# One activation for the squares of a spectrum, and one eviction of a convolution chunk issued earlier

### What is the reference?

```python
# layer 0: x = x + frft(_gn(x)), per channel, order alpha
Y = _frft2d(Xc, alpha, alpha)                      # complex, 256 x 256
out = jnp.concatenate([jnp.abs(Y), jnp.angle(Y) / PI], axis=1)
out = jnp.einsum('oc,bchw->bohw', w, out)          # w is 32 x 64
# layer 1: x = x + conv5x5(_gn(x))
xp = jnp.pad(x, ((0, 0), (0, 0), (p, p), (p, p)), mode='reflect')
out_fft = jnp.einsum('bihw,oihw->bohw', jnp.fft.fft2(xp), w_fft)
```

### What does the change do?

The two Square activations of a channel (real and imaginary part, 128x512 each) become one of 128x1024. The input `trf` is stored as (half, part, column) and is now read in that order; the output `sq` is stored as (part, half, column) and is written through a permuted view, so that the layout of both stays. In the step in which tall part 0's high halves and chunk 47 meet, and again two steps later for tall part 1 and chunk 48, ACT now issues the eviction `rows_out(k, 1)` ahead of `tall_hi(f)`.

```diff
             def squares(m):
                 act.wait_ge(S["y_free"], m + 1)
                 wait(act, "u_done", m - 1)
-                for i in range(2):
-                    ins = A.activation(sq[:, m % 2, i], trf[:, m % 4, :, i, :], ACT.Square)
-                ins.then_inc(S["sq_done"], 1)
+                A.activation(sq[:, m % 2].rearrange("p i j w -> p j i w"), trf[:, m % 4], ACT.Square).then_inc(S["sq_done"], 1)
...
                 if channel(n - 2):
                     squares(n - 2)
+                if chunk_at(n, -2) is not None:
+                    rows_out(chunk_at(n, -2), 1)
                 if tall_at(n, 1) is not None:
                     tall_hi(tall_at(n, 1))
-                if chunk_at(n, -2) is not None:
-                    rows_out(chunk_at(n, -2), 1)
```

### Where does the old version spend its time?

How to read it: one execution, slowest core, us unless ns; L and a number is a source line. 1 busy time by engine, 2 the same in 40 slices (tenths; PEclk the granted TensorE clock), 3 DMA queues, 4 the chain that set the end, 5 groups by cost and what they waited for, 6 DMA issues and landing times.

```text
span 1787.9 us, 24686 instructions
## 1 busy us (share of the span) xinstructions
PE 1674.3 (94%) x8209; PEld 847.5 (47%) x8209; DVE 1321.2 (74%) x1805; ACT 1277.2 (71%) x1755; POOL 1299.3 (73%) x1100
## 2 busy tenths in 40 slices
PE   2889999988998899999999999999999999998999
PEld 1334434444553455555555555555554544443444
DVE  7687878789888999777789999778789844443222
ACT  1488888877888899777778999777778972223431
POOL 1477777767777898878777889878777883335873
PEclk8999999999999999999999999999999999999999
DMA  4122223278764246777743346777632359973431
GB/s 135 43 78 100 89 89 106 84 271 290 268 222 137 94 141 231 247 250 261 273 135 124 124 137 243 257 262 255 232 111 85 117 186 336 353 256 113 140 128 65
DMA packets 224669, 315.85 MB, mean 177 GB/s; under 512 B 17648, under 2 KB 158496, under 8 KB 224544
## 3 DMA queue, kind: packets, MB, share of 16 engines
q1 hardware_dynamic: 224544, 314.28, 51.8%
HBM read 179.11 MB, written 134.74 MB: 176 GB/s over the span
## 4 chain that ended last, share of the span: by engine, by line
PE 68%; DVE 14%; ACT 10%; issue 6%; POOL 2%; DMA 0%; ACTq 0%; SPq 0%; POOLq 0%; DVEq 0%
PE psum L1143 22%; PE psum L1099 12%; PE psum L1088 12%; PE psum L1122 11%; PE psum L1167 7%; ACT L574 3%; ACT Z L549 2%; DVE trf L839 2%; DVE pol L862 2%; PE psum L1110 2%; DVE bst L674 1%; ACT pol L574 1%; DVE Z L833 1%; ACT sq L563 1%; ACT trf L575 1%
## 5 line engine op out<-in xcount | busy, mean ns | idle before, releaser
L1143 PE MATMUL psum<-conv_in,convw 128*128 128x512 f16 x2205 | 497.6, 381 | 11.2 <-DVE Gfull L885 7.2
L1099 PE MATMUL psum<-Grow,split 128*128 128x512 f16 x1536 | 365.5, 389 | 44.0 <-DVE Z L833 36.8
L1143 PEld LDWEIGHTS psum<-conv_in,convw 128*128 128x128 f16 x2205 | 213.1, 97 | 288.5 <-issue 38.4
L449 POOL TENSOR_TENSOR sq<-sq,pol 128x512 f32<-128x512 f32 x128 | 171.2, 1338 | 146.2 <-ACT sq L570 146.2
L1099 PEld LDWEIGHTS psum<-Grow,split 128*128 128x128 f16 x1536 | 150.6, 101 | 237.4 <-issue 71.8
L1122 PE MATMUL psum<-Gcol,Z 128*128 128x254 f16 (+1 forms) x2064 | 259.4, 273 | 0.2 <-issue 0.2
L1088 PE MATMUL psum<-arena,mixw 128*128 128x512 f32 x512 | 240.3, 597 | 12.0 <-issue 11.1
L833 DVE TENSOR_TENSOR Z<-psum,Z 128x1024 f16<-128x1024 f32 x128 | 156.1, 1220 | 124.7 <-ACT Z L549 124.6
L1110 PE MATMUL psum<-Gfull,Z 128*128 128x512 f16 x1008 | 225.8, 381 | 6.7 <-DVE trf L839 5.7
L1122 PEld LDWEIGHTS psum<-Gcol,Z 128*128 128x128 f16 x2064 | 201.4, 98 | 59.8 <-issue 28.0
L412 POOL TENSOR_TENSOR conv_in<-x1t,conv_in 128x520 f16<-128x520 f32 x147 | 198.7, 1380 | 30.1 <-ACT conv_in L587 30.1
(11 more groups left out here) (184 smaller groups left out, 2728.5 us busy)
## 6 DMA issues: line engine op xcount, KB each, us to landing
pol_dram<-pol SPq DMA_DIRECT2D x128, 512.0 KB, 2.9
arena<-pol_dram SPq DMA_DIRECT2D x128, 512.0 KB, 5.4
raw<-x SPq DMA_DIRECT2D x64, 512.0 KB, 4.1
arena<-x SPq DMA_DIRECT2D x128, 256.0 KB, 5.3
x_dram<-arena SPq DMA_DIRECT2D x256, 128.0 KB, 2.7
x1t<-x_dram SPq DMA_DIRECT2D x49, 640.0 KB, 4.9
out<-Gfull SPq DMA_DIRECT2D x196, 128.0 KB, 2.3
raw<-x_dram SPq DMA_DIRECT2D x10, 896.0 KB, 5.1
```

Source lines behind the costliest of these rows:

```text
L449: G.tensor_tensor(sq[:, m % 2, 0], sq[:, m % 2, 1], pol[:, m % 4, :, 0, :], ALU.add).then_inc(S["d_done"], 1)
L1099: ins = T.matmul(psum[:, f, :], split[:, k, xt, f, c, kb, :], Grow[:, gt, kb].rearrange("p i r -> p (i r)"), start=(kb, xt, gt) == terms[0 ...
L1143: ins = T.matmul(psum[:, 5 + n, :], convw[:, b % 2, wt, (0, 2, 1)[n], kx, :], conv_in[:, k % 2, xt, blocks, 4 - kx:4 - kx + W], start=(kx, ...
```

### What were the times without the change?

| | before |
|---|---|
| median time of 3 runs | 1790.62 us |
| the profiled execution's own time | 1789.91 us |
| its span in the profile | 1787.9 us |
| PE busy | 1674.3 us (94%) |
| ACT busy | 1277.2 us (71%) |
| DVE busy | 1321.2 us (74%) |
| POOL busy | 1299.3 us (73%) |
| ACT squares (L563) | 256 of 128x512, 147.0 us in all, 623 ns each |
| PE idle before the first transform (L1099) | 44.0 us, of it 36.8 until the DVE instruction of L833 |
| PE idle before the chunks (L1143) | 11.2 us, of it 7.2 until the DVE instruction of L885 |

### What did the forecast say?

PE was taken to bound most of the kernel, but not where the change acts. Gains of 8.5 + 4 + 1 = 13.5 us, less about 1 us, gave 1790.6 - 12.5 = 1778 us, range 1773 to 1784.

### What happened to the run time?

New time over old: 0.9933, so faster.

The kernel takes 1778.92 us (1778.72 to 1779.91 in 4 runs) against 1791.05 us (1789.93 to 1792.5 in 4 runs) of the kernel before: ratio 0.9933, 95% interval 0.9916 to 0.995: 12.1 us less by the medians, and between 9.0 and 15.0 us by the interval. The profiled execution took 1778.78 us, its span is 1776.8 us.

What follows compares the result with a forecast made beforehand.

Steps and rivals of the forecast that it cites:

- the tail: Chunk 48's matmuls before the tall parts: wait and slow matmuls both go, 5.8 + 2.7 = 8.5 us less.
- the squares: One 128x1024 Square instead of two: 0.11 us less per channel, 4 us in the wide stage, about 1 us in folded channels.
- small waits: A deduction of about 1 us from the summed gain of 13.5 us, with no place given.
- The wait of 5.85 us: In chunk 48 PE waits for DVE's L885, held by chunk 47's eviction behind the tall cast; removing it gives 5.8 us.
- The slow matmuls behind the wait: Chunk 48's 30 matmuls, slow after PE's idle time, take 6.8 us instead of 9.55: 2.7 us less.
- Nearly all of the tail's gain: Of the tail's 8.5 us nearly all reaches the kernel's end, as PE is busy 83.89 of the last 87 us.
- 36 channels x 0.11 = 4: Wide stage: each of 36 channels passes on the full 0.11 us saved on its squares, 4 us in all.
- the loop: Wide stage: ACT and DVE loop of 8.62 us through squares, L839 copy, arctangent, eviction of Z and L833; PE waits 0.46 us.
- The folded channels before the chunks: Only the 20 folded channels before the chunks leave PE some idle time; about 1 us gained there.
- Beside the chunks: Folded channels running alongside the chunks: PE is busy 99.88 of 100, so nothing is gained.
- The way to the other side: Permuted write takes 1.35 us, not 1.04: 0.2 us more in some 60 channels, tail's gain eaten, 1795 us; slower had 0.02.

### Why was the prediction right: the tail nearly exact, the squares too large?

The forecast was 12.5 us less (1778 us): 8.5 from the tail, 4 and 1 from the squares, less 1 for small waits. 12.1 us were measured. **The main cause is that ACT's eviction of a convolution chunk from PSUM no longer stands behind the cast for the first tall part, which waits for POOL: with that order alone the kernel took 1781.85 us against 1790.77 beside it, 8.9 of the 12.1 us.** That the total fits within 0.4 us is in part luck: the tail gave 0.4 us more than its 8.5, the squares alone 3.0 instead of 5, and the 1 us taken off "for small waits", which named no wait, covered half of that.

**The wait of 5.85 us was ACT's order, not work.** The prediction read from the trace that the eviction of chunk 47 could have run at about 1635 us and ran at 1642.83 only because ACT sat 5.97 us in front of the cast ahead of it, waiting for POOL. That held: in the kernel after, the two evictions start at 1632.12 and chunk 48's 45 matmuls run in one piece of 9.91 us, and they do so too in the kernel that has the new order alone.

**The slow matmuls behind the wait were PE's clock.** The prediction put 2.7 us on them. The trace of before gives a granted clock of 0.50 from 1644 to 1648 us, the lower of the two levels (1.2 against 2.4 GHz), right behind 5.85 us of idle time; in the kernel after it is 1.00 there. With the old order and 26 matmuls put into PE's wait, whose values are not used, the clock stayed at 1.00, the 30 matmuls behind it took 6.67 instead of 9.55 us, and the kernel gained 2.3 us by the ratio (0.7 to 3.9). The Trainium skill, "TensorE: Matmul & The Clock Gate", section "What's actually happening", says that the slow clock is the default and that activity releases it; the run with the extra matmuls agrees. The two terms, 5.8 + 2.7 = 8.5 us, compare with 8.91 us between the first matmul of chunk 48 and the first tall one (18.66 us before, 9.75 after).

**Nearly all of the tail's gain was to reach the end.** All of it did: from the first matmul of the tall parts, which follow the last chunk, to the last one it is 129.68 us before and after.

**The squares were to bring 4 us in the wide stage (the first 38 channels) and 1 us behind it.** With the single Square alone the kernel took 1787.7 us, 3.0 us less by the ratio (1.4 to 4.7); that excludes 5 but not 4, and the traces say where the rest stayed. The size of the instruction was nearly right: 1.056 us was measured where 1.04 was estimated, so 0.094 us saved and not 0.11. The term that was mis-sized is "36 channels x 0.11 = 4". From channel 11 to 37 the saving moves PE by 1.56 us in 26 channels, 0.060 us each; over 36 channels that would be 2.2 us. The squares do lie on the loop, as was claimed, but not in every step: cut into eight instructions in the 38 wide channels, at 1.71 us instead of 1.15, they cost the kernel 12.1 us, and from channel 11 to 37 0.34 of each 0.56 us arrived.

**Which steps gave nothing.** Of the 26 steps from channel 11 to 37, 16 got 0.07 to 0.12 us shorter and 10 did not (less than 0.03). In 9 of those 10 the rows put the end of the loop on POOL, not on ACT. DVE's signed angle (L862 before, L860 after) reads two tensors in SBUF, and it starts inside POOL's product of L445. On the timeline of the kernel before:

```profile
206.59 1.23 DVE L833 TENSOR_TENSOR Z<-psum,Z 128x1024 f16<-128x1024 f32 x1 [0.61 <-ACT Z L549]
207.19 1.27 POOL L445 TENSOR_TENSOR pol<-trf,sq 128x512 f32<-128x512 f32 x1
...
207.73 1.27 DVE L862 SCALAR_TENSOR_TENSOR pol<-pol,trf 128x512 f32<-128x512 f32 x1
```

and of the kernel after:

```profile
208.23 1.23 DVE L831 TENSOR_TENSOR Z<-psum,Z 128x1024 f16<-128x1024 f32 x1 [0.52 <-ACT Z L549]
208.93 1.27 POOL L445 TENSOR_TENSOR pol<-trf,sq 128x512 f32<-128x512 f32 x1
...
209.37 1.37 DVE L860 SCALAR_TENSOR_TENSOR pol<-pol,trf 128x512 f32<-128x512 f32 x1
```

DVE's Z instruction is 1.64 us later than in the other trace and POOL's product 1.74, so ACT has gained 0.10 us on POOL. The angle starts with DVE, but ends with POOL: 0.54 us behind the end of POOL's product in both traces (208.46 to 209.00, 210.20 to 210.74). Behind the angle DVE runs the copy that releases the next squares (209.53 and 211.27 us, 1.74 us apart like POOL's product), so the angle's end sets the next step. The angle takes 1.37 instead of 1.27 us, and the 0.10 us are gone. All 9 steps look like this one, in the trace of the full change and in that of the single Square alone: the angle takes 0.07 to 0.12 us longer than in the trace of before and ends 0.54 to 0.55 us behind POOL's product. In the 16 steps with a gain its length stays within 0.03 us. The squares cut into eight try it from the other side: they bring ACT 0.56 us later, and in the step shown here the angle takes 0.70 us instead of 1.27, still ends 0.55 us behind POOL's product, and the step gets no longer. The tenth step without a gain, a long one of 10.94 us at the end of the wide stage, keeps the angle's length; what holds it is open. No run moved POOL's product by itself.

**The folded channels before the chunks were put at 1 us; about 1 us is seen, but not clear of chance.** From channel 37 to 60 the lead over the trace of before grows by 2.78 us with the whole change and 1.66 us with the squares alone, but by 1.55, 0.58 and 0.48 us in the three kernels that keep the old squares in these channels: a difference of the means of 1.35 us, with a scatter of about as much among executions. **Beside the chunks nothing was expected and nothing is seen:** from channel 60 to 127 the lead goes from 2.15 to 1.99 us with the whole change and from 0.58 to 0.51 with the squares alone.

**The way to the other side did not come.** It was that the permuted write takes 1.35 us instead of 1.04; it took 1.056. Its sum was also wrong: 60 channels x 0.2 us = 12 us more gives 1794 us with the tail's gain kept, and about 1803 with it eaten, not 1795.

**What the two traces alone would have said wrongly.** The trace after is 2.14 us ahead of the trace before when the tail begins, less than the 3.0 us measured for the squares, for it loses 0.52 us between channels 0 and 2 and 1.1 us at channel 11. Both losses also stand in the trace of the kernel that changed the eviction alone, which is the old kernel up to there (0.71 and 1.2 us); they are chance of an execution, and the profiled execution of before, at 1789.91 us one of the quicker ones (its median beside the experiments is 1790.77), happened to have neither.

### What carries over to other kernels?

An in-order engine that waits for a slow neighbour also holds back whatever stands behind it: look for a long idle time of a half-idle engine just ahead of an instruction that the bottleneck waits for, and issue the one that is ready first. When the wait that goes is one of PE's, count the slow matmuls behind it too; here they were 1.3 to 2.9 us on top of 5.85. A small saving on a loop of several engines should be multiplied by the steps in which that engine is really the last to close the loop, not by all of them; here that was 16 of 26. The number holds for a small saving alone: a larger change of the same instruction meets other limits step by step: of the 10 steps that gained nothing from the shorter squares, 6 lost about 0.5 us when the squares were cut into eight. Two traces of one execution each should be compared step by step, since chance moved equal instructions by more than 1 us at single places.

### What did the runs show of the hardware?

A tiny DVE instruction took eight times its length, by a tie of a few hundredths of a us. At channel 10 the normalisation factor (128x2, two inputs in SBUF) meets POOL's sum of L449. In the kernel with 26 extra matmuls in PE's late wait, DVE starts just ahead of POOL:

```profile
134.55 0.16 DVE L711 SCALAR_TENSOR_TENSOR gn<-gw,gn 128x2 f32<-128x2 f32 x1
134.56 1.29 POOL L449 TENSOR_TENSOR sq<-sq,pol 128x512 f32<-128x512 f32 x1 [1.25 <-ACT sq L570]
```

In the kernel with the new order of the evictions alone, whose instructions are the same up to here, it starts just behind:

```profile
135.16 1.26 POOL L449 TENSOR_TENSOR sq<-sq,pol 128x512 f32<-128x512 f32 x1 [1.24 <-ACT sq L570]
135.17 1.27 DVE L711 SCALAR_TENSOR_TENSOR gn<-gw,gn 128x2 f32<-128x2 f32 x1
```

It then takes 1.27 us, to within 0.02 us of the end of POOL's instruction, and PE loses another 1.2 us on the trace of before from channel 10 to 11, while the other kernel loses 0.06. Of the six traces, three lost the tie (1.19 to 1.27 us) and three won it (0.16 us). The Trainium skill, "SBUF — State Buffer", section "Who interferes with whom", says that a DVE instruction with two SBUF inputs and a GpSimd instruction that reads SBUF exclude each other, and that the order of issue decides who blocks; both pairs agree with it, and so does the signed angle on DVE, which ends 0.54 us behind POOL's product in the trace of before and in that of after.

PE's clock at the start is another such chance. The 12 matmuls of channel 1 take 2.75 us in the trace of before, with a granted clock of 1.00 from 54 to 60 us, and 4.12 to 4.44 us in the traces of the other five kernels, with 0.72 there, although up to that point two of them issue the very instructions of before. So a trace of one execution can't tell 2 us of gain from none, and the traces were compared from channel 11 on.

One instruction less of the same elements saves ACT 0.094 us: two squares of 128x512 take 1.15 us, one of 128x1024 1.056, eight of 128x128 1.71. The permuted output costs nothing that can be seen: from eight instructions to two, neither permuted, each one less saves 0.093 us, which puts a single one at 1.057 us (an estimate from these two times), and the permuted one took 1.056.
